# A tensor XS for one product fewer per tile, and the softmax's multiplication by its reciprocal moved to GpSimd

### What does this kernel compute?

```python
terrain = jnp.tile(concat([xg, slope, aspect_cos, aspect_sin]), (1, C, 1, 1))   # xg: mean of x over channels
h = lrelu(bn_eval(conv(terrain, tfp_w1, tfp_b1), bn1_g, bn1_b))
flow_pref_logits = conv(h, tfp_w2, tfp_b2)
cur = flow_pref_logits
for _ in range(3):
    w = softmax(cur, axis=1)                       # 8 directions
    u = concat([w, flow_pref_logits], axis=1)
    d = lrelu(bn_eval(conv(u, fuc_w1, fuc_b1, pad=1), bn2_g, bn2_b))
    cur = cur + conv(d, fuc_w2, fuc_b2)
final_fw = softmax(cur, axis=1)
convergence = sigmoid(calculate_inflow(final_fw))
entropy = -sum(final_fw * log(final_fw + 1e-08), axis=1) / log(8.0)
potential = conv(x, carver_w, carver_b, pad=1)     # 3x3, 64 -> 128 channels
gully, ridge = split(potential, 2, axis=1)
combined = concat([x, convergence * gully, entropy * ridge], axis=1)
return x + conv(combined, fusion_w, fusion_b)      # 1x1, 192 -> 64 channels
```

### Which lines change?

The three products with WC become two. A new tensor XS holds, in its lower 64 partitions, x two lines down at the left column, and in its upper 64 the same at the middle column; one product with both weights stacked takes the two taps, and the third stays on XH. GpSimd copies the lower half of XS and ScalarE the upper, piece by piece. The softmax's multiplication by the reciprocal goes from VectorE to GpSimd: `normalise(s - 1)`, ahead of the x piece of slot s, waits for VectorE's reciprocal through the new semaphore `scale_made`.

```diff
--- before.py
+++ after.py
@@ -58,8 +58,8 @@
 PIECE_FREE = (1, 2, 4, 5, 7, 7)
 PIECE_NEED = (1, 2, 2, 3, 4, 4, 5, 5)
 HALF = TPB // 2
-HI = 2
-LO = 2
+HI = 3
+LO = 3
 TABLES = "natural_log_exp_and_others"
 
 
@@ -200,7 +200,7 @@
 
         WA = sb("WA", [P, 9, P], f32r)
         WB = sb("WB", [P, 3, P], f32r)
-        WC = sb("WC", [P, 3, P], f32r)
+        WC = sb("WC", [P, 2, P], f32r)
         WX = sb("WX", [P, P], f32r)
         cbias = sb("cbias", [P, 1])
         VEC = sb("VEC", [P, 10])
@@ -215,6 +215,7 @@
         XO = sb("XO", [P, WR, WP])
         XH = sb("XH", [P, WR, WP], f32r)
         XL = sb("XL", [P, WR, WP], f32r)
+        XS = sb("XS", [P, CR, W], f32r)
         CB = sb("CB", [P, 2, HALF * BANK])
         T = sb("T", [P, BANK])
         SZ = sb("SZ", [P, 2, BANK])
@@ -305,6 +306,7 @@
         exp_in = sem("exp_in")
         exp_out = sem("exp_out")
         w_made = sem("w_made")
+        scale_made = sem("scale_made")
         ln_done = sem("ln_done")
         inflow_made = sem("inflow_made")
         decay_made = sem("decay_made")
@@ -612,6 +614,14 @@
                     pool.sem_inc(mean_made, 1)
                 yield
 
+            def normalise(s):
+
+                n = S.soft_no[S.soft[s]]
+                e, mx = E[:, n % 2], MX[:, n % 2]
+                over = shifted(mx, [[CR, 2], [1, CR], [0, FL]])
+                pool.wait_ge(scale_made, n)
+                nc.gpsimd.tensor_tensor(by_pixel(e), by_pixel(e), over, ALU.mult).then_inc(w_made, 1)
+
             adding, sloping = iter(()), iter(())
             chunks = 0
             for s in S.slots():
@@ -625,6 +635,8 @@
                     sloping = squared_slope(nc.gpsimd, pool, c, k)
                 for _ in range(2):
                     next(sloping, None)
+                if s - 1 in S.soft:
+                    normalise(s - 1)
                 piece = S.piece_at(s)
                 if piece is not None:
                     b, q = piece
@@ -638,6 +650,8 @@
                     pool.wait_ge(lo_made, LO * n + 1)
                     nc.gpsimd.tensor_tensor(XL[0:C, lines], XF[:, lines], XH[0:C, lines].bitcast(f32),
                                             ALU.subtract).then_inc(lo_made, 1)
+                    low = slice(max(2, q * PSL), q * PSL + PSL)
+                    nc.gpsimd.tensor_copy(XS[0:C, low.start - 2:low.stop - 2], XF[:, low, 0:W]).then_inc(lo_made, 1)
                 b = S.block_at(s, LOGITS_AT + 1)
                 if b is not None:
                     rows("lw", b)
@@ -748,6 +762,9 @@
                     above = max(1, q * PSL)
                     nc.scalar.activation(XL[C:P, lines], XF[:, lines], ACT.Copy).then_inc(hi_made, 1)
                     nc.scalar.activation(XH[C:P, above - 1:q * PSL + PSL - 1], XF[:, above:q * PSL + PSL],
+                                         ACT.Copy).then_inc(hi_made, 1)
+                    low = slice(max(2, q * PSL), q * PSL + PSL)
+                    nc.scalar.activation(XS[C:P, low.start - 2:low.stop - 2], XF[:, low, 1:1 + W],
                                          ACT.Copy).then_inc(hi_made, 1)
                 m = S.tile_at(s - 1)
                 if m is not None:
@@ -834,7 +851,9 @@
                 cols = slice(m * C, m * C + C)
                 for dst, t0, src in ((WB[0:C, :, cols], 0, banks[0][0:C, 0:3 * C]),
                                      (WB[C:P, :, cols], 3, banks[0][0:C, 3 * C:6 * C]),
-                                     (WC[0:C, :, cols], 6, banks[1][0:C, 0:3 * C])):
+                                     (WC[0:C, 0:1, cols], 6, banks[1][0:C, 0:C]),
+                                     (WC[C:P, 0:1, cols], 7, banks[1][0:C, C:2 * C]),
+                                     (WC[0:C, 1:2, cols], 8, banks[1][0:C, 2 * C:3 * C])):
                     src = src.rearrange("p (t m) -> p t m", m=C)
                     nc.vector.tensor_tensor(dst, src, WA[0:C, t0:t0 + src.shape[1], cols].bitcast(f32), ALU.subtract)
             for half in range(2):
@@ -887,9 +906,7 @@
                     e, mx, sm = E[:, n % 2], MX[:, n % 2], SM[:, n % 2]
                     dve.wait_ge(exp_out, n)
                     c.step(nc.vector.tensor_reduce(sm, e.rearrange("p c n -> p (c n)").rearrange("p (n k) -> p n k", k=FL), AXX, ALU.add))
-                    c.step(nc.vector.reciprocal(mx, sm))
-                    over = shifted(mx, [[CR, 2], [1, CR], [0, FL]])
-                    nc.vector.tensor_tensor(by_pixel(e), by_pixel(e), over, ALU.mult).then_inc(w_made, 1)
+                    nc.vector.reciprocal(mx, sm).then_inc(scale_made, 1)
 
                 if s in S.conv and S.conv[s][0] != "lc":
                     kind, b, g = S.conv[s]
@@ -1101,9 +1118,9 @@
                     nc.tensor.matmul(acc[:], WA[:, tap], XL[:, o + dr:o + dr + 2, dc:dc + W], start=(tap == 0), stop=False)
                 for dc in range(3):
                     nc.tensor.matmul(acc[:], WB[:, dc], XH[:, o:o + 2, dc:dc + W], start=False, stop=False)
-                for dc in range(3):
-                    last = nc.tensor.matmul(acc[:], WC[:, dc], XH[:, o + 2:o + 4, dc:dc + W], start=False, stop=(dc == 2))
-                last.then_inc(sums_made, 1)
+                nc.tensor.matmul(acc[:], WC[:, 0], XS[:, o:o + 2], start=False, stop=False)
+                nc.tensor.matmul(acc[:], WC[:, 1], XH[:, o + 2:o + 4, 2:2 + W], start=False,
+                                 stop=True).then_inc(sums_made, 1)
 
             hp(("mean", 0))
             pe.wait_ge(fused_lo, 1)
```

### What does the profiler show before the change?

The page is one execution under the profiler, slowest core; times in us unless marked ns, Lnnn a source line. Parts: engine busy times, 40 slices in busy tenths (PEclk is TensorE's granted clock), DMA queues, the critical chain, the costliest instruction groups (busy, mean ns, idle before and its releaser), DMA issues.

```text
span 3264.8 us, 46781 instructions
## 1 busy us (share of the span) xinstructions
PE 3070.9 (94%) x14016; PEld 2144.9 (66%) x14016; DVE 2484.1 (76%) x4185; ACT 2093.8 (64%) x3567; POOL 1818.2 (56%) x2624
## 2 busy tenths in 40 slices
PE   0566999999999999999999999999999999999999
PEld 0233776667767776677767677677776777777777
DVE  5135787888878887888878888888877777877775
ACT  1346666667667666766666666667666666766543
POOL 3634666566565656655665655665564445444443
PEclk9879999999999999999999999999999999999999
DMA  5313555555555555555555556555544444454564
GB/s 149 108 44 85 126 132 135 121 129 134 127 127 130 131 127 126 132 136 125 128 128 127 129 132 137 121 128 133 133 104 107 110 102 107 109 113 104 123 126 106
DMA packets 282441, 394.35 MB, mean 121 GB/s; under 512 B 32416, under 2 KB 257296, under 8 KB 257520
## 3 DMA queue, kind: packets, MB, share of 16 engines
q1 hardware_dynamic: 280800, 388.82, 51.6%
q10 hardware_dynamic: 1392, 2.55, 0.3%
HBM read 278.84 MB, written 69.21 MB: 107 GB/s over the span
## 4 chain that ended last, share of the span: by engine, by line
PE 88%; ACT 3%; DVE 3%; issue 3%; DMA 1%; POOL 1%; ACTq 0%; SPq 0%; DVEq 0%; POOLq 0%
PE PP L1101 31%; PE CP L1037 14%; PE PP L1103 10%; PE PP L1105 10%; PE TP L1083 7%; PE HP L1051 4%; PE PX L1095 4%; PE OP L1067 3%; PE HP L1047 2%; PE HP L1006 2%; PE HP L1002 1%; DMA XO<-in_tfp 1%; ACT HD L694 1%; DVE PX L880 0%; DVE T L877 0%
## 5 line engine op out<-in xcount | busy, mean ns | idle before, releaser
L1101 PE MATMUL PP<-XL,WA 128*128 128x512 f32 x4608 | 1160.2, 396 | 0.0
L1101 PEld LDWEIGHTS PP<-XL,WA 128*128 128x128 f32 x4608 | 869.9, 189 | 193.9 <-issue 1.0
L639 POOL TENSOR_TENSOR XL<-XO,XH 64x774 fp32r<-64x774 f32 x384 | 715.2, 1863 | 30.8
L1037 PE MATMUL CP<-WT,K 128*128 128x512 f32 x1024 | 562.2, 631 | 31.7 <-ACT LC L779 20.2
L757 ACT ACTIVATE SZ<-PX 64x512 f32<-64x512 f32 x512 | 304.7, 595 | 438.4 <-DVE PX L880 431.7
L877 DVE SCALAR_TENSOR_TENSOR T<-PP,cbias,CB 128x512 f32<-128x512 f32 x512 | 378.6, 740 | 262.4 <-PE PP L1105 259.7
L580 POOL COPY WW<-HW 128x256 f32<-128x256 f32 x256 | 104.2, 407 | 746.3 <-DMA HW<-E 746.3
L637 POOL CAST XH<-XO 64x774 fp32r<-64x774 f32 x384 | 318.1, 829 | 235.8 <-PE PP L1105 233.6
L1103 PE MATMUL PP<-XH,WB 128*128 128x512 f32 x1536 | 443.1, 396 | 0.0
L1105 PE MATMUL PP<-XH,WC 128*128 128x512 f32 x1536 | 442.6, 396 | 0.0
L938 DVE TENSOR_TENSOR XO<-PX,SZ 64x512 f32<-64x512 f32 x512 | 350.1, 684 | 115.4 <-ACT SZ L757 106.0
(11 more groups left out here) (144 smaller groups left out, 3942.0 us busy)
## 6 DMA issues: line engine op xcount, KB each, us to landing
CB<-ce_maps SPq DMA_DIRECT2D x256, 512.0 KB, 6.9
XO<-in_x SPq DMA_DIRECT2D x120, 576.0 KB, 5.9
out<-XO SPq DMA_DIRECT2D x128, 512.0 KB, 4.4
XC<-in_x SPq DMA_DIRECT2D x112, 512.0 KB, 4.0
HW<-E SPq DMA_DIRECT2D x512, 56.0 KB, 1.9
HW<-E SPq DMA_DIRECT2D x512, 7.5 KB, 2.0
HL<-LE SPq DMA_DIRECT2D x128, 56.0 KB, 2.2
LC<-in_x SPq DMA_DIRECT2D x5, 1024.0 KB, 14.1
```

Source lines behind the costliest of these rows:

```text
L639: nc.gpsimd.tensor_tensor(XL[0:C, lines], XF[:, lines], XH[0:C, lines].bitcast(f32), ALU.subtract).then_inc(lo_made, 1)
L1037: nc.tensor.matmul(CP[:], K1[:, 1 if tile[0] == "lc" else 0, :], WT[:, n % 2], start=True, stop=True).then_inc(conv_made, 1)
L1101: nc.tensor.matmul(acc[:], WA[:, tap], XL[:, o + dr:o + dr + 2, dc:dc + W], start=(tap == 0), stop=False)
```

### How fast was the old version?

| quantity | value |
|---|---|
| time, median of 3 runs | 3272.7 us (3268.5 to 3272.75) |
| the profiled execution's own time | 3266.57 us |
| its span, first to last instruction | 3264.8 us |
| mean granted TensorE clock | 0.985 |
| TensorE (PE) busy | 3070.9 us (94%), 14016 matmuls |
| VectorE (DVE) busy | 2484.1 us (76%) |
| ScalarE (ACT) busy | 2093.8 us (64%) |
| GpSimd (POOL) busy | 1818.2 us (56%) |
| chain that ended last | PE 88%, ACT 3%, DVE 3%, issue 3%, DMA 1%, POOL 1% |

### What did the forecast say?

The prediction took TensorE as the bound, busy 397.5 of 400 us. From 3,272.7 us it took 119 us for the removed products and added 26 us for order: about 3,180 us, 8 times in 10 between 3,150 and 3,245 us.

### Faster or slower?

New time over old: 0.9821, so faster.

The changed kernel takes 3210.87 us (median of 4 runs, 3207.08 to 3215.98) against 3271.45 us for the kernel before, its median over four runs, one more than above: a ratio of 0.9821, 95% interval 0.9803 to 0.9839. The medians are 60.6 us apart.

The account below looks back on a forecast made before the run.

Parts of the forecast that it names:

- both terms of the sum: Over the whole kernel: 119 us taken away with one TensorE product per tile, and 26 us charged for order over 64 blocks.
- The product taken away: On TensorE, one WC product fewer in each of 512 tiles was to take away 119 us.
- The price of one product: On TensorE, three products in a row cost 0.70 us, so one costs 0.233 us.
- all of it on the path that sets the end: On TensorE, the whole 119 us of removed products was to shorten the kernel, ending near 3,153 us without new waits.
- What the added work gives back: In the slots behind GpSimd's wait for the reciprocal, almost no slack: 0.4 us charged per block, 26 us over 64 blocks.
- the wait for the reciprocal ahead of a piece: On GpSimd, it delays that piece, the next and the border copies by some microseconds; TensorE's transposes need those copies.
- no bound: On ScalarE, added copies raise its work from 275 to about 314 us per 400 us, so it does not become the bound.
- The multiplication on GpSimd: In the softmax, 256 multiplications add 202 us to GpSimd, which must now wait for the reciprocal before a piece.
- Its price on GpSimd: Each softmax multiplication on GpSimd was to take about 0.79 us, as its addition of 128x256.
- The forecast's way to end slower: GpSimd's copies over 2 us late per block; at 2.3 us (147 us), about 3,300 us. Slower by over 0.2%: 0.10.

### Why the prediction held, and where its terms were off

In what follows a step is the distance between the starts of TensorE's product into PX in two tiles, a block is eight steps, and the ramp is the time before the first tile. In twelve of the first 55 blocks GpSimd, and then ScalarE and VectorE, also finish the mean and the slope of the next half image; the 43 others are called steady.

The kernel became faster because TensorE does one product fewer in each of its 512 tiles: with that product left out and nothing added, it took 3163.85 us against 3267.95 us. The change as a whole took 3210.87 us: the work added on ScalarE and GpSimd holds TensorE up and gives 47 us of the gain back. The direction was forecast, and the time lies in the forecast range of 3,150 to 3,245 us, but 31 us above the likeliest value of 3,180 us, and both terms of the sum share in that.

**The product taken away was sized at 119 us, and is worth 104 us.** The price of one product, 0.233 us, was right: eight of them are 1.86 us, and a steady block gained 1.82 us. The step that failed is "all of it on the path that sets the end". In the twelve blocks with the slope's work, and in the last nine, other waits set part of the pace already: the twelve gained 1.09 us each, the last nine 13.0 us together, and TensorE's waits there grew by 13 us in total when the product went.

**What the added work gives back was sized at 26 us, 0.4 us per block, and measured 47 us.** The prediction charged it to GpSimd: the wait for the reciprocal ahead of a piece, then late border copies, then TensorE's transposes. That mechanism is in the trace, but not in the steady blocks, where TensorE never waits for those copies: the waits grow from 8.3 to 30.4 us in total, by 5.1 us in the ramp and by 16.0 us in the blocks with the slope's work. The profiled executions of the changed kernel and of the one with the product left out lie 56 us apart, more than the medians. These are 14.3 us in the ramp, 18.0 in the 43 steady blocks, 17.9 in the twelve and 5.8 in the last. With GpSimd's copies of XS left out, 11.3 of the 17.9 us came back. In the ramp 6.1 us are the wait for the first load; it took 34.7 to 38.2 us in every other kernel, with and without XS, so nothing shows that it comes of the change. The cause of the rest of the ramp's loss stays open.

**In the steady blocks the added wait is ScalarE's, which the prediction had put down as no bound.** The 0.4 us per block that the prediction charged is what these blocks lost (45.52 against 45.10 us), but that is chance: the engine and the wait are other ones. ScalarE's 314 us of work in 400 were right (312 measured), and the mean said nothing of the one slot where its queue is longest. The last piece of work there is LC, the logits' part of the 3x3 convolution, scaled, which ScalarE reads out of CP; the kernel has TensorE wait for that before it writes CP again. The timeline of the changed kernel in that slot (SZ, ScalarE's copy of half of PX, and WT, its copy of TensorE's transposes, 0.59 and 0.60 us, stand between XS and HD, the hidden layer, and are left out):

```profile
1157.84 0.85 ACT L763 ACTIVATE XL<-XO 64x774 fp32r<-64x774 f32 x1
...
1158.60 0.83 ACT L764 ACTIVATE XH<-XO 64x774 fp32r<-64x774 f32 x1
...
1159.07 0.39 PE L1112 MATMUL PX<-XL,WX 128*128 128x512 f32 x1
...
1159.34 0.83 ACT L767 ACTIVATE XS<-XO 64x768 fp32r<-64x768 f32 x1
...
1161.31 0.77 ACT L708 ACTIVATE HD<-HP,GB 128x512 f32<-128x512 f32 x1
...
1161.97 0.78 ACT L796 ACTIVATE LC<-CP,GB 128x512 f32<-128x512 f32 x1
...
1162.34 0.40 PE L1122 MATMUL PP<-XH,WC 128*128 128x512 f32 x1
...
1162.89 1.10 PE L1054 MATMUL CP<-WT,K 128*128 128x512 f32 x2 [0.16 <-ACT LC L796]
...
1164.18 0.48 PE L1112 MATMUL PX<-XL,WX 128*128 128x512 f32 x1
```

ScalarE's queue is XL, XH, the new XS (0.83 us), SZ, WT, HD and LC, without a gap worth naming from 1157.84 to 1162.75. TensorE starts its last product of the tile at 1162.34 and could go on 0.23 us later, as it does when nothing holds it; it goes on at 1162.89, after LC. The same step with the product left out alone, where there is no XS:

```profile
1129.67 0.85 ACT L749 ACTIVATE XL<-XO 64x774 fp32r<-64x774 f32 x1
...
1130.43 0.83 ACT L750 ACTIVATE XH<-XO 64x774 fp32r<-64x774 f32 x1
...
1130.90 0.39 PE L1095 MATMUL PX<-XL,WX 128*128 128x512 f32 x1
...
1132.40 0.77 ACT L694 ACTIVATE HD<-HP,GB 128x512 f32<-128x512 f32 x1
...
1133.07 0.78 ACT L779 ACTIVATE LC<-CP,GB 128x512 f32<-128x512 f32 x1
...
1133.93 0.63 PE L1105 MATMUL PP<-XH,WC 128*128 128x512 f32 x2
...
1134.40 1.02 PE L1037 MATMUL CP<-WT,K 128*128 128x512 f32 x2
...
1135.61 0.47 PE L1095 MATMUL PX<-XL,WX 128*128 128x512 f32 x1
```

LC ends at 1133.85, 0.55 us before TensorE comes for it at 1134.40. From one product into PX to the next it is 4.71 us here and 5.11 us in the changed kernel. With XS's copy issued behind LC instead of ahead of it, this step took 4.72 us again: the cause of this wait is shown. The kernel then took 3200.63 us, 10 us less and not the 21 us that this step was taken to be worth, because another wait stood right behind it: the first step grew from 6.46 to 6.74 us. There VectorE's subtraction for E runs beside GpSimd's and holds back VectorE's PX, ScalarE's SZ behind it, and the activation of D at the end of ScalarE's queue. Leaving ScalarE's copies out altogether gave the same two steps and 3194.94 us; leaving GpSimd's out gave 3194.26 us, with the gain in the twelve blocks.

**The multiplication on GpSimd was counted as a cost, and is a gain here.** The step that failed is that GpSimd's wait for VectorE's reciprocal costs time in the blocks. Put back on VectorE with XS kept, the kernel took 3230.22 us, 19 us more than the changed one. Moved alone, without XS, it took 3267.98 us against 3267.95. Its price on GpSimd was set too high (0.63 us measured, 0.79 us estimated), which changed nothing, as GpSimd had room. What was not seen is what its wait does to GpSimd's timetable: the subtraction for XL starts later and then misses VectorE's subtraction for E in two of the three tiles of a block that have one. In the third the two meet in every steady block, where it costs TensorE nothing. VectorE's subtraction between 400 and 2200 us (count, shortest, median and longest in ns, first and last start), in the kernel before, in the one with XS and the multiplication on VectorE, and in the changed one:

```profile
L954 DVE TENSOR_TENSOR E<-CUR,MX x114: 424/1378/2026, 407.6 to 2179.1; 128x256 f32<-128x256 f32 x114
```

```profile
L971 DVE TENSOR_TENSOR E<-CUR,MX x115: 424/1190/2081, 407.8 to 2194.2; 128x256 f32<-128x256 f32 x115
```

```profile
L971 DVE TENSOR_TENSOR E<-CUR,MX x116: 424/426/1509, 418.1 to 2190.9; 128x256 f32<-128x256 f32 x116
```

The median falls from 1378 and 1190 to 426 ns; ScalarE's exponential, which waits for it, and everything behind it in ScalarE's queue come that much earlier. With the multiplication on VectorE beside XS, the step behind the first of these subtractions grew one for one with it once it took over about 0.9 us, and the steady blocks took 45.89 us against 45.52. In the profiled executions the changed kernel is 25 us shorter behind the ramp (16 of them in the steady blocks) and 11 us longer in it. A shorter subtraction is worth nothing by itself: moving the multiplication without XS brought the median to 426 ns too, and the time stayed. And with the product left out alone, no XS in ScalarE's queue, the same subtraction took up to 2.05 us, but the step behind it took 6.77 us in all 43 steady blocks.

The forecast's way to end slower, copies late by over 2 us per block, did not come: the work added costs 0.7 us per block in the mean (47 us over 64).

### What carries over to other kernels?

When a product is taken off the bounding engine by giving others a copy to make, price the product by itself, and then go through the slot in which the helper's queue is longest: here 0.83 us added to one queue that had 0.55 us to spare cost 0.4 us in every steady block, although the engine was busy only 312 us in 400. Put a helper's new work behind the instructions that the bounding engine waits for next, not ahead of them, and look for a second wait close behind the first: here removing 0.39 us from one step brought 0.28 us back in another. Where two engines can block each other, as VectorE and GpSimd do here, look at when their instructions start, and not only at how long the engines are busy.

### What did the runs show of the hardware?

VectorE's subtraction of 128x256 elements with both inputs in the on-chip memory takes 0.42 us alone. It took 1.78 us in a case of the kernel with XS and the multiplication on VectorE, and 1.92 us in one of the kernel without ScalarE's copies of XS, where it started 0.34 and 0.21 us after GpSimd's subtraction of 64x774. It then ended 0.29 us after GpSimd's; in all 75 such meetings in the steady blocks of the kernel before, and in all 43 of the changed kernel, it ended 0.28 or 0.29 us after. GpSimd's took 1.83 and 1.84 us in these cases, and 1.85 us in the mean of the changed kernel. So the one that came second waited for the other, which lost nothing. The other order is in the traces too: where VectorE's subtraction had started first, 27 times in the kernel with the product left out alone, GpSimd's took 1.91 to 2.13 us, and the longer, the more of VectorE's was still to run. The Trainium skill states this on the page "SBUF — State Buffer", section "Who interferes with whom": a VectorE instruction with two inputs in SBUF contends with a GpSimd instruction that reads SBUF, the contention is an exclusive lock, and the order of issue decides which of the two is held up. The traces here agree with it in both orders.

A wait of TensorE costs more than its idle time shows. In the step shown above for the changed kernel the profile puts down 0.16 us of idle time to LC, but the next product starts 0.32 us later than it could have, and the step is 0.40 us longer. Over the 43 steady blocks of the changed kernel the profile shows 6.7 us of idle time, and these steps are 17.0 us longer than with the product left out alone.
